# Tile-group order, first-pairs order and interleaved left products in an exact-float LoRA layer

### What does this kernel compute?

```python
result = jnp.einsum('bsd,od->bso', x, base_weight) + base_bias
A = lora_A_w[adapter_ids]
Bw = lora_B_w[adapter_ids]
h = jnp.einsum('bsd,brd->bsr', x, A)
lora_out = jnp.einsum('bsr,bor->bso', h, Bw)
return x + (result + lora_out)
```

### What was edited?

It moves instructions and adds none. In the start-up, the 12 groups of eight matmuls of the first pair's right columns get another order, with VectorE, ScalarE and GpSimd following; VectorE and ScalarE handle h of pair 1 ahead of (or between) the two tiles of x of pair 2; and VectorE's part of h of pair 2 moves ahead of half a table. In `one_pair`, the high products of the left columns go main, edge for each k, where they went eight times edge and then eight times main.

```diff
             nc.gpsimd.tensor_copy(ids_f[:, :], ids_in[:, :]).then_inc(ids_step, 1)
             pool.wait_ge(ids_step, 1)
             nc.gpsimd.tensor_scalar(ids_neg[:, :], ids_f[:, :], 0.0, float(NADAPT), ALU.is_lt, ALU.mult).then_inc(ids_step, 1)
+            add_panel(2)
+            add_panel(3)
             pool.wait_ge(ids_step, 2)
             nc.gpsimd.tensor_tensor(ids_f[:, :], ids_f[:, :], ids_neg[:, :], ALU.add).then_inc(ids_step, 1)
             pool.wait_ge(ids_step, 3)
             nc.gpsimd.tensor_scalar(ids_ok[:, :], ids_f[:, :], 0.0, float(NADAPT - 1), ALU.max, ALU.min).then_inc(ids_step, 1)
             pool.wait_ge(ids_step, 4)
-
-            add_panel(2)
-            add_panel(3)
             for g in range(2, NW // 2):
                 pool.wait_ge(w_landed[2 * GROUP_ORDER[g]], 16 * NQ)
                 for n in (2 * g, 2 * g + 1):
...
             for n in range(2, 6):
                 high_w(n)
             high_a(0, 0, True)
+            high_w(6)
             high_a(0, 1, True)
-            high_w(6)
             high_w(7)
             keep_h_low(0, 0)
             high_b(0, 0, True)
...
             high_b(1, 1)
             keep_first(0, 0)
             keep_second(0, 0)
-            high_x(2, 0, 0)
-            high_x(2, 0, 1)
             keep_h_low(1, 0)
             high_h(1, 0)
             keep_h_low(1, 1)
             spread_rest(1, 0)
+            high_x(2, 0, 0)
             high_h(1, 1)
             spread_rest(1, 1)
+            high_x(2, 0, 1)
             keep_first(1, 1)
             keep_second(1, 1)
             high_a(2, 0)
...
                     multiply(main[t][:, 0:g.main], xh[:, b, t, k, :], wl1[:, k, g.main_cols[t]])
                 return low
 
-            def right_group(t, g):
-
-                cols = slice(2 * P * g, 2 * P * g + 2 * P)
-                high = slice(H2_AT + cols.start, H2_AT + cols.stop)
+            def group_cols(g):
+
+                return slice(2 * P * g, 2 * P * g + 2 * P), slice(H2_AT + 2 * P * g, H2_AT + 2 * P * g + 2 * P)
+
+            def group_high(t, g):
+
+                cols, high = group_cols(g)
+                pe.wait_ge(xh_ready, t + 1)
                 pe.wait_ge(w_high_ready, 2 * g + 2)
                 for k in range(KT):
                     multiply(right[t][:, cols], xh[:, 0, t, k, :], wh[:, k, high], first=g == 0 and k == 0)
+
+            def group_x_low(t, g):
+
+                cols, high = group_cols(g)
                 pe.wait_ge(xl_ready, t + 1)
                 for k in range(KT):
                     multiply(right[t][:, cols], xl[:, t, k, :], wh[:, k, high])
+
+            def group_w_low(t, g):
+
+                cols, high = group_cols(g)
                 pe.wait_ge(w_ready, 2 * g + 2)
                 for k in range(KT):
                     mm = multiply(right[t][:, cols], xh[:, 0, t, k, :], wl2[:, k, cols])
...
             pe.wait_ge(x_is_turned, 1)
             for _ in range(FILLERS):
                 multiply(prod[0][:, :], s1[:, 0, :], s1[:, 0:HALF // P, :], first=True, last=True)
-            pe.wait_ge(xh_ready, 1)
-            right_group(0, 0)
-            pe.wait_ge(xh_ready, 2)
-            right_group(1, 0)
-            right_group(0, 1)
-            right_group(1, 1)
+            group_high(0, 0)
+            group_x_low(0, 0)
+            group_high(1, 0)
+            group_w_low(0, 0)
+            group_w_low(1, 0)
+            group_high(0, 1)
+            group_high(1, 1)
+            group_x_low(0, 1)
+            group_x_low(1, 0)
+            group_x_low(1, 1)
+            group_w_low(0, 1)
+            group_w_low(1, 1)
             plain_main(0, 0, 1, 6)
             plain_edge(0, 0, 0)
             plain_main(0, 0, 0, 8).then_inc(xl_used[0], 1)
...
                     mm.then_inc(xl_used[t], 1)
                 for t in range(2):
                     for k in range(KT):
+                        main_high(SKEW, b, t, k)
                         mm = edge_high(SKEW, b, t, k)
                     mm.then_inc(h_done[t], 1)
-                    for k in range(KT):
-                        main_high(SKEW, b, t, k)
                 pe.wait_ge(first_ready, p)
                 for t in range(2):
                     for k in range(KT):
...
             nc.vector.memset(s1[:, :, :].bitcast(F32), 1.0).then_inc(s1_filled, 1)
             turn_x(0, 0, True)
             turn_w(0)
+            turn_w(1)
             low_x(0, 0, 0, True)
-            turn_w(1)
+            turn_x(0, 1, True)
             low_w(0)
             low_w(1)
-            turn_x(0, 1, True)
             turn_w(2)
+            turn_w(3)
             low_x(0, 0, 1, True)
-            turn_w(3)
             dve.wait_ge(bias_split, 1)
             nc.vector.tensor_tensor(bias_parts[:, 1, :], bias_in[:, :], bias_parts[:, 0, :].bitcast(F32),
                                     ALU.subtract).then_inc(bias_split, 1)
...
             low_w(4)
             low_w(5)
             turn_a(0, 0, True)
+            turn_w(6)
             turn_a(0, 1, True)
-            turn_w(6)
             low_a(0, 0)
+            turn_w(7)
             low_a(0, 1)
-            turn_w(7)
             low_w(6)
             low_w(7)
             turn_b(0, 0, True)
...
             low_b(1, 0)
             low_b(1, 1)
             second_table(0)
+            turn_h(1, 0)
             turn_x(2, 0)
+            low_h(1, 0)
             turn_x(2, 1)
-            turn_h(1, 0)
+            turn_h(1, 1)
             second_table(1)
-            low_h(1, 0)
-            turn_h(1, 1)
+            low_h(1, 1)
             fourth_table(0)
-            low_h(1, 1)
             turn_a(2, 0)
             turn_a(2, 1)
             low_x(2, 0, 0)
...
             low_b(2, 1)
             sums(3, 1, False)
             third_table(0)
+            turn_h(2, 0)
             third_table(1)
-            turn_h(2, 0)
             turn_a(3, 0)
             turn_a(3, 1)
             low_h(2, 0)
```

### What does the profiler show before the change?

How to read it: one execution, slowest core, us unless ns; L and a number is a source line. 1 busy time by engine, 2 the same in 40 slices (tenths; PEclk the granted TensorE clock), 3 DMA queues, 4 the chain that set the end, 5 groups by cost and what they waited for, 6 DMA issues and landing times.

```text
span 731.0 us, 14674 instructions
## 1 busy us (share of the span) xinstructions
PE 716.8 (98%) x4170; PEld 641.9 (88%) x4170; DVE 549.5 (75%) x1014; ACT 356.6 (49%) x1175; POOL 156.1 (21%) x111
## 2 busy tenths in 40 slices
PE   5999999999999999999999999999999999999997
PEld 4988999889999889999889999889999889999886
DVE  5989788777788777788777788777788777788752
ACT  3466554554444554443554443554444454444443
POOL 5300132221122221122221122221122221122210
PEclk9999999999999999999999999999999999999999
DMA  9957677755667655667655667655567655667441
GB/s 203 173 162 229 211 210 213 210 168 166 160 181 205 196 168 167 158 181 206 197 168 166 159 183 204 196 170 166 158 183 205 198 168 165 158 183 204 145 130 58
DMA packets 124006, 130.33 MB, mean 178 GB/s; under 512 B 13393, under 2 KB 107602, under 8 KB 123986
## 3 DMA queue, kind: packets, MB, share of 16 engines
q1 hardware_dynamic: 123986, 130.10, 63.2%
HBM read 79.70 MB, written 50.33 MB: 178 GB/s over the span
## 4 chain that ended last, share of the span: by engine, by line
PE 91%; SPq 3%; DVE 2%; ACT 2%; issue 1%; DMA 1%; DVEq 0%
PE prod L630 29%; PE right L630 25%; PE main L630 19%; PE edge L630 18%; DMA a_raw<-in_L_cond_lora_A_w 1%; SPq L240 1%; ACT h_stat L512 1%; DVE x_turned L827 1%; SPq L233 0%; SPq L255 0%; SPq L264 0%; DVE b_turned L877 0%; ACT h_stat L519 0%; DVE t L936 0%; ACT xh L482 0%
## 5 line engine op out<-in xcount | busy, mean ns | idle before, releaser
L630 PE MATMUL prod<-t,s 128*128 128x512 f32 x696 | 162.5, 389 | 0.0
L630 PEld LDWEIGHTS prod<-t,s 128*128 128x128 f32 x696 | 130.6, 188 | 27.2
L462 POOL TENSOR_TENSOR s<-xl,s 128x1024 fp32r<-128x1024 f32 x29 | 70.6, 2436 | 389.2 <-PE right L630 381.6
L630 PE MATMUL right<-wh,xh 128*128 128x512 f32 (+1 forms) x512 | 119.3, 384 | 1.3 <-ACT wh L525 0.9
L512 ACT CAST h_stat<-h_high 32x32 fp32r<-32x32 f32 x512 | 110.4, 216 | 7.2
L630 PEld LDWEIGHTS right<-wh,xh 128*128 128x128 f32 x512 | 92.7, 188 | 19.2 <-issue 1.3
L453 POOL TENSOR_TENSOR s<-xh 128x1024 fp32r<-128x1024 f32 x29 | 70.1, 2417 | 146.9 <-PE prod L630 93.7
L502 ACT COPY h_low<-edge 128x32 f32<-128x32 f32 x64 | 11.9, 185 | 145.8 <-PE edge L630 145.4
L630 PE MATMUL edge<-wh,xh 128*128 128x288 f32 (+1 forms) x512 | 78.8, 296 | 0.0
L827 DVE STREAM_TRANSPOSE x_turned<-x_raw 128x1024 f32<-128x1024 f32 x64 | 75.6, 1218 | 3.3 <-DMA x_raw<-in_x 3.3
L630 PE MATMUL main<-wh,xh 128*128 128x288 f32 (+1 forms) x512 | 77.6, 294 | 0.0
(11 more groups left out here) (90 smaller groups left out, 1061.1 us busy)
## 6 DMA issues: line engine op xcount, KB each, us to landing
x_raw<-in_x SPq DMA_DIRECT2D x256, 128.0 KB, 3.3
out<-res SPq DMA_DIRECT2D x64, 512.0 KB, 3.0
b_moving<-b_bounce SPq DMA_DIRECT2D x192, 128.0 KB, 3.1
b_bounce<-b_split SPq DMA_DIRECT2D x64, 256.0 KB, 2.3
a_raw<-in_L_cond_lora_A_w SPq DMA_DIRECT2D x128, 64.0 KB
b_raw<-in_L_cond_lora_B_w SPq DMA_DIRECT2D x128, 64.0 KB, 1.9
w_raw<-in_L_cond_base_weight SPq DMA_DIRECT2D x16, 128.0 KB, 4.0
w_raw<-in_L_cond_base_weight SPq DMA_DIRECT2D x8, 256.0 KB, 8.0
```

Of the source, the lines that this page charges most:

```text
L462: nc.gpsimd.tensor_tensor(s4[:, :, :], xl[:, 0].bitcast(F32), s2[:, :, :].bitcast(F32), ALU.subtract).then_inc(s4_ready, 1)
L630: return nc.tensor.matmul(bank, stationary, moving, start=first, stop=last, skip_group_check=True)
```

### What were the times without the change?

| | before |
|---|---|
| time, median of 3 (lowest, highest) | 731.72 us (731.61, 732.21) |
| the profiled execution's own time | 732.86 us |
| its span in the profile | 731.0 us |
| TensorE busy | 716.8 us (98%) |
| VectorE busy | 549.5 us (75%) |
| ScalarE busy | 356.6 us (49%) |
| GpSimd busy | 156.1 us (21%) |
| granted TensorE clock | 1.00 in every stretch read |
| TensorE busy from 94 to 700 us | all of it |

### What did the forecast say?

TensorE was taken to bound the kernel, never idle from 94 to 700 us; the terms -1.4 - 0.2 - 0.9 + 0.9 = -1.6 us gave about 730.1 us, between 728.4 and 731.7.

### Faster or slower?

Change in run time: +0.6%.

The changed kernel took 736.57 us, median of six runs (735.40 to 737.59), against 732.19 us for the kernel before in the same comparison (731.61 to 732.58): a ratio of 1.006, 95% interval 1.0049 to 1.0072. It is slower by about 4.4 us. The profiled execution took 735.91 us, and its span is 734.1 us, 3.1 us over the span before. Beside the longer time stands a wider spread: 2.2 us from the fastest to the slowest run, where the kernel before has 1.0 us.

A forecast was written before the change was run, and what follows sets the result against it.

The forecast's parts named there:

- Pair 1's wait for h goes, -1.4 us: Pair 1: with h put ahead of pair 2's x, h is spread over a microsecond before its product: -1.4 us.
- The start ends 0.2 us earlier: Start-up: reordered first groups still wait for the fourth weight panel and end only about 0.2 us earlier: -0.2 us.
- Alternating main and edge, -0.9 us: Left high products, 29 pairs: alternation may save 2 ns a matmul, about -1.8 us; counted as -0.9.
- the other reading: Left high products: the older alternating loop's 124 ns may come from its mix of 288 and 256 columns, not alternation.
- h comes later but costs nothing in steady pairs, and 0.9 us in the last: Both h_done about 1.05 us later: no wait in steady pairs, +0.9 us in the last pair, where nothing covers it.
- waits for the tables: After the start: its gains are lost in a later wait for the tables; part of the slower case, 734.4 us.
- own way to end slower: Alternation costs 2 ns a matmul (+1.8 us) and start gains are lost: 734.4 us; slower by over 0.2% had chance 0.05.

### Why was the prediction wrong?

It forecast 730.1 us, faster by 1.6 us; the kernel is slower by 4.4 us. The main cause of the measured outcome is that three of the moved pieces put something on TensorE's path, each small: one line in VectorE's list (h of pair 2 between the halves of the third table), GpSimd's adapter ids behind two weight panels, and the late h of the last pair. With these three undone and the rest of the change in place, the kernel took 731.77 us, a ratio of 1.000 to before (0.9991 to 1.0009). Undone one at a time they gave back 1.1, 1.6 and 1.4 us. The moved line was also put alone into the kernel before, which then took 734.03 us, a ratio of 1.0025 (1.0014 to 1.0035), 1.95 us of the loss.

**Pair 1's wait for h goes, -1.4 us.** This step failed. The wait for h did go, and h was spread by 60.70 us where before it was by 63.01. But the product waits for two things, and the profile before named the later one only. The other, `b_moving`, comes at the end of a chain of DMA issues by SyncE that begins with the adapter ids; the prediction did not follow it, and did not see that the same change delays the ids by 2.45 us (first adapter load at 21.88 us against 19.43). In the changed kernel the product waited 1.1 us for `b_moving` and began at 63.51 us, 0.45 us later than before. With the ids finished first again it began at 62.57 us with no wait, and the kernel took 734.97 us in place of 736.57. The Trainium skill (Perfetto Trace Analysis, Identifying Dependency Chains) says to look up the semaphores that an instruction waits on, and notes that an instruction waiting on several engines can have some of its conditions in separate instructions ahead of it; this case agrees, with 1.4 us of one wait replaced by 1.1 us of another.

Even with the ids on time there was little to gain, for two reasons. In the changed kernel `b_moving` landed 3.47 us after SyncE began to read it (59.93 to 63.40); by that, an estimate, it landed at about 62.7 us before, 0.4 us ahead of the product. And what is gained in pair 1 stops at VectorE in pair 3: with all three pieces undone the product began 0.44 us earlier than before, and TensorE then stood 0.41 us for a VectorE sum that ended at 96.58 us, against 96.22 before.

**The start ends 0.2 us earlier.** This step failed too: it ended 1.15 us later. The prediction saw the wait for the fourth weight panel, and at full clock its term would about have held: the seven groups behind that wait began at 20.72 us and, at 0.96 us each, would have ended 0.3 us earlier than before. What it put at nothing is the clock. After a gap of 2.1 us the granted clock was 0.50 (1.2 GHz) until about 25 us, and the seven groups took 8.17 us instead of 6.72. The Trainium skill (TensorE: Matmul & The Clock Gate, What's actually happening) calls the throttled state the default, from which activity releases the engine; the rows agree, with 0.50 after the gap and 1.00 again from 25 us on, TensorE being busy in between. In the traced execution this cost nothing at the end: with eight filler matmuls in the gap the clock stayed at 1.00, the next stage began 1.0 us sooner, and the wait for `b_moving` grew to 2.2 us. With the three pieces undone, where the product no longer waits and TensorE's start lies on the path, it goes with a longer time: six runs with a mean clock of 1.000 took 731.24 to 731.77 us, and five with 0.996 to 0.998 took 732.85 to 733.02. With the ids alone put first no such difference shows (734.97 and 735.30 us with 1.000, 734.93 and 734.99 us with 0.997).

**Alternating main and edge, -0.9 us.** Mis-sized: 28 pairs got 0.2 us shorter in all, and 32 matmuls take 4.23 us (132.2 ns each) in alternation and in series alike. The 124 ns of the older alternating loop, from which the term was taken, came with a 256-column partner; the prediction named that as the other reading and gave it half the weight.

**h comes later but costs nothing in steady pairs, and 0.9 us in the last.** Right: TensorE has no idle time from 200 to 700 us, and in the last pair the stretch from the second product to the last was 19.44 us long, against 18.36 us with the old order in that pair alone; so changed, the kernel took 735.17 us.

**What the sum left out.** The one line that moved h of pair 2 between two halves of the third table had no term. The prediction spoke of waits for the tables only as a risk of an earlier start. The line made VectorE wait 2.22 us where it had not waited at all, since h was not there any sooner; all that VectorE did next came 2.3 us later, and TensorE stood 0.32 us in pair 2 and 0.95 us in pair 3. With the restart after these, pairs 2 and 3 took 1.75 us longer up to the left low products of pair 3. The prediction's own way to end slower was another: it had alternation cost 2 ns a matmul, and alternation cost nothing.

The terms as the traces have them are 0.45 up to pair 1, 1.75 in pairs 2 and 3, -0.2 in steady pairs and 1.08 at the end: 3.1 us, the difference of the two spans. The medians differ by 4.4 us. The other 1.3 us are the distance of the two traced executions from their medians: that of the kernel before took 732.86 us, 0.67 above its median, and that of the changed one 735.91 us, 0.66 below. What makes other executions of the changed kernel slower is not placed; that it is the late DMA chain is suggested, not shown, by the changed kernel with the ids first, which gained 1.6 us in its median, 0.94 us in its trace at pair 1, and lost most of the spread.

### What carries over to other kernels?

When a change takes away a wait, ask for every semaphore of the waiting instruction when it is signalled, and follow the second one back as well: here it had ended an estimated 0.4 us ahead of the instruction, and the same change delayed it. In an in-order engine, an operation moved ahead gains nothing if its input comes no sooner; it only turns the work behind it into work after a wait, and a bottleneck engine may pay for that two stages later. Work made later is hidden in steady state and shows in the last round, where nothing runs behind which it could hide.

### What did the runs show of the hardware?

- After a gap of 2.1 us in TensorE's weight loads (1.9 us in its matmuls) the granted clock fell to 0.50, within about a microsecond of the next matmuls; six or seven of them began in a microsecond then, where there are ten or eleven at full clock. Before the change the longest gaps of this stretch were 1.3 and 1.2 us in the weight loads (0.9 and 0.95 us in the matmuls), and the clock stayed at 1.00. The fall does not come in every execution: with the three pieces undone, whose traced execution has a gap of 2.3 us and the fall, six of eleven runs show a mean clock of 1.000.
- Two accumulating banks in turn, over one stationary tile with 288 columns each, are as fast as one bank in series: 4.23 us for 32 matmuls either way.
- SyncE's DMA issues can be a chain of their own: about 0.4 to 0.8 us for each, in program order, from 21.88 us to the transfer that began at 60.83 us and held TensorE in pair 1.
